# Expert tiles' weights through four raw buffers instead of two, the first four loads requested during the scatters, and ScalarE's rounding moved in two loops

**Profiler page.** How to read it: one execution, slowest core, us unless ns; L and a number is a source line. 1 busy time by engine, 2 the same in 40 slices (tenths; PEclk the granted TensorE clock), 3 DMA queues, 4 the chain that set the end, 5 groups by cost and what they waited for, 6 DMA issues and landing times.

```text
span 1640.3 us, 18388 instructions
## 1 busy us (share of the span) xinstructions
PE 1331.0 (81%) x6484; PEld 1120.6 (68%) x6484; DVE 1060.7 (65%) x1880; ACT 564.5 (34%) x883; POOL 687.4 (42%) x318
## 2 busy tenths in 40 slices
PE   4998897998894788838889889987899888967528
PEld 4897785897782787726767677766677677755416
DVE  7598566498563444447765233589469956995984
ACT  2302212302211666625445435344543444422001
POOL 3320112720005555474003433668447744763552
PEclk9899787799795999969999999999999999977858
DMA  4300011400006788852001322222112222100001
GB/s 167 141 27 13 14 33 46 142 26 1 0 7 213 231 242 247 238 171 68 0 1 58 103 96 78 66 69 78 67 56 84 71 71 71 65 14 26 26 26 39
DMA packets 51947, 130.83 MB, mean 80 GB/s; under 512 B 6400, under 2 KB 29968, under 8 KB 51728
## 3 DMA queue, kind: packets, MB, share of 16 engines
q1 hardware_dynamic: 44016, 111.96, 21.7%
q0 software_dynamic: 4608, 12.59, 2.3%
q10 hardware_dynamic: 3232, 5.11, 0.9%
HBM read 107.35 MB, written 22.28 MB: 79 GB/s over the span
## 4 chain that ended last, share of the span: by engine, by line
PE 43%; DVE 22%; POOL 13%; issue 9%; ACT 6%; DMA 6%; SPq 0%; ACTq 0%; DVEq 0%; POOLq 0%
PE bank L357 13%; PE bank L360 12%; PE bank L361 12%; DMA raw<-in_l1e 5%; POOL w_lo L535 4%; POOL w_lo L493 3%; DVE G L379 3%; POOL VW L379 3%; DVE bank L1941 2%; DVE acc L1965 2%; ACT w_hi L1294 2%; POOL xs L501 2%; DVE F L1965 1%; ACT w_hi L1110 1%; PE bank L678 1%
## 5 line engine op out<-in xcount | busy, mean ns | idle before, releaser
L535 POOL TENSOR_TENSOR w_lo<-raw,w_hi 128x1536 fp32r<-128x1536 f32 x48 | 169.2, 3526 | 268.2 <-ACT w_hi L1294 252.9
L357 PE MATMUL bank<-x_hi,w_hi 128*128 128x512 f32 (+1 forms) x560 | 221.9, 396 | 65.1 <-POOL w_lo L535 37.9
L360 PE MATMUL bank<-x_lo,w_hi 128*128 128x512 f32 (+1 forms) x560 | 214.6, 383 | 0.0
L361 PE MATMUL bank<-x_hi,w_lo 128*128 128x512 f32 (+1 forms) x560 | 213.8, 382 | 0.0
L357 PEld LDWEIGHTS bank<-x_hi,w_hi 128*128 128x128 f32 x560 | 111.0, 198 | 97.4 <-POOL w_lo L535 49.3
L357 PE MATMUL bank<-hid_hi,w_hi 128*128 128x512 f32 x328 | 133.8, 408 | 30.6 <-DVE hid_lo L1896 17.6
L493 POOL TENSOR_TENSOR w_lo<-raw,w_hi 128x1024 fp32r<-128x1024 f32 (+1 forms) x48 | 121.6, 2533 | 86.3 <-ACT w_hi L1110 85.3
L361 PE MATMUL bank<-hid_hi,w_lo 128*128 128x512 f32 x328 | 131.5, 401 | 0.0
L360 PE MATMUL bank<-hid_lo,w_hi 128*128 128x512 f32 x328 | 131.5, 401 | 0.0
L1394 ACT ACTIVATE hid_hi<-bank 128x512 fp32r<-128x512 f32 x96 | 57.4, 598 | 197.0 <-DVE bank L1941 197.0
L361 PEld LDWEIGHTS bank<-x_hi,w_lo 128*128 128x128 f32 x560 | 110.8, 198 | 20.0
(11 more groups left out here) (404 smaller groups left out, 3587.8 us busy)
## 6 DMA issues: line engine op xcount, KB each, us to landing
raw<-in_skill SPq DMA_DIRECT2D x32, 768.0 KB, 4.3
raw<-in_l1e SPq DMA_DIRECT2D x38, 513.0 KB, 4.6
raw<-in_shared SPq DMA_DIRECT2D x16, 768.0 KB, 4.2
base<-xs SPq DMA_DIRECT2D x38, 256.0 KB, 3.5
ys<-F SPq DMA_DIRECT2D x38, 256.0 KB, 5.0
K<-in_l3e SPq DMA_DIRECT2D x16, 512.0 KB, 3.6
raw<-in_l0c SPq DMA_DIRECT2D x12, 512.0 KB, 3.6
raw<-in_qkv SPq DMA_DIRECT2D x8, 768.0 KB, 4.6
```

Source lines behind the costliest of these rows:

```text
L357: i = nc.tensor.matmul(out, sh, mh, start=first, stop=False)
L360: nc.tensor.matmul(out, sh, ml, start=False, stop=False)
L361: return nc.tensor.matmul(out, sl, mh, start=False, stop=last)
L535: nc.gpsimd.tensor_tensor(w_lo[n % W3_SLOTS][:], raw[n % 2][:], w_hi[n % W3_SLOTS][:].bitcast(F32), ALU.subtract).then_inc(w_ready.sem, 1)
```

**Timings so far.**

- measured, median of 3: 1632.66 us (1631.66 to 1633.89)
- the profiled execution: 1642.15 us, span 1640.3 us
- busy over the span: PE 1331.0, PEld 1120.6, DVE 1060.7, ACT 564.5, POOL 687.4 us
- expert weights' loads: 38 of 513.0 KB, median 4.6 us from issue to landing
- expert rows' loads, results' stores: 38 and 38 of 256.0 KB, 3.5 and 5.0 us

**Computes.**

```python
# layer 1: 2048 tokens, D = H = 256, E = 15, K = 3
logits = xt @ router_W + router_b
top_p, top_i = jax.lax.top_k(jax.nn.softmax(logits), K)
cw = zeros(n, E).at[arange(n)[:, None], top_i].set(top_p)
h = relu(einsum('nd,edh->neh', xt, eW1) + eb1)
ye = einsum('neh,ehd->ned', h, eW2) + eb2
x = x + shared(xt) + einsum('ned,ne->nd', ye, cw)
...
# layer 3, conditioning: per batch the shared MLP and two of eight, D = 256, I = 1024
out = gelu(x @ gate_w) * (x @ up_w) @ down_w   # weighted and summed over the three
```

**Patch.** Four raw buffers serve the expert tiles (two of them lie in the tensor `VW`, idle in that stage). The first four loads are requested as soon as the table of tiles is there, ahead of the waits for the zeroing and the scatters; the others as before in the loop, each waiting for the low part of the tile four before it. In ScalarE's loop over expert tiles the rounding of the weights goes behind the relu and rounding of hidden values. In layer 3's first batch ScalarE rounds the next chunk ahead of a tile's gelu; the other batches keep their order.

```diff
-RAW_SLOTS, W_SLOTS, W3_SLOTS = 2, 4, 3
+RAW_SLOTS, RAW1_SLOTS, W_SLOTS, W3_SLOTS = 2, 4, 4, 3
...
+        raw1 = [raw[0][:], raw[1][:], VW[:, 0, 0:CW], VW[:, 1, 0:CW]]
+
+        raw1_turns = (TILES1 + RAW1_SLOTS - RAW_SLOTS) // RAW1_SLOTS
+
+        def raw_turn(g):
+
+            if g < C_L1:
+                return g // RAW_SLOTS + 1
+            return C_L1 // RAW_SLOTS + raw1_turns + (g - C_L1 - TILES1) // RAW_SLOTS + 1
+
+        def raw_at(g):
+
+            j = g - C_L1
+            if 0 <= j < TILES1:
+                i, turn = j % RAW1_SLOTS, j // RAW1_SLOTS + 1
+                return raw1[i], raw_in[i](0, turn + (C_L1 // RAW_SLOTS if i < RAW_SLOTS else 0))
+            return raw[g % RAW_SLOTS][:], raw_in[g % RAW_SLOTS](0, raw_turn(g))
...
             sp.wait_ge(*tab_ready(0, 1))
+
+            def expert_weights(j):
+                e1 = sp.value_load(tab[0:1, 0, j:j + 1], min_val=0, max_val=ROUTED - 1)
+                if j < RAW_SLOTS:
+                    sp.wait_ge(*w_ready(0, C_L1 + j + 1 - RAW_SLOTS))
+                elif j < RAW1_SLOTS:
+                    sp.wait_ge(*wbot_ready(PAIRS - 1, 2))
+                else:
+                    sp.wait_ge(*w_ready(0, C_L1 + j + 1 - RAW1_SLOTS))
+                sp.dma_start(raw1[j % RAW1_SLOTS][:, 0:1024 + KD], A["l1e"][bass.ds(e1, 1)]
+                             ).then_inc(raw_in[j % RAW1_SLOTS].sem, 16)
+
+            for j in range(RAW1_SLOTS):
+                expert_weights(j)
             sp.wait_ge(*zeroed(0, ROUTED))
             sp.wait_ge(*scattered(PAIRS - 1, 2 * NT * TOP1))
             for j in range(TILES1):
-                e1 = sp.value_load(tab[0:1, 0, j:j + 1], min_val=0, max_val=ROUTED - 1)
                 row1 = sp.value_load(tab[0:1, 1, j:j + 1], min_val=0, max_val=ROWS1 - SLOTS1)
                 if j >= 4:
                     sp.wait_ge(*xT1_ready(0, j - 3))
                 sp.dma_start(xt[j % 4], slots1(A["xs"], row1)).then_inc(xt_in[j % 4].sem, 16)
-                chunk(C_L1 + j, A["l1e"][bass.ds(e1, 1)], 1024 + KD)
+                if j >= RAW1_SLOTS:
+                    expert_weights(j)
                 if j >= Y_LAG:
                     store_y(j - Y_LAG)
...
-                if j + 3 < TILES1:
-                    i, g = j + 3, C_L1 + j + 3
-                    if i >= 4:
-                        act.wait_ge(*e1_hi(0, i - 3))
-                    act.wait_ge(*raw_in[g % 2](0, g // 2 + 1))
-                    nc.scalar.activation(eb[:, i % 4, :], raw[g % 2][:, 1024:1024 + KD],
-                                         ACT.Copy).then_inc(eb_ready.sem, 1)
-                    split_hi(g)
                 if 0 <= j + 1 < TILES1:
...
                     nc.scalar.activation(hid_hi[i % 2][:, 0, :], hbank[i % 2][:], ACT.Copy).then_inc(e1_hi.sem, 1)
+                if j + 3 < TILES1:
+                    i, g = j + 3, C_L1 + j + 3
+                    if i >= 4:
+                        act.wait_ge(*e1_hi(0, i - 3))
+                    src, loaded = raw_at(g)
+                    act.wait_ge(*loaded)
+                    nc.scalar.activation(eb[:, i % 4, :], src[:, 1024:1024 + KD],
+                                         ACT.Copy).then_inc(eb_ready.sem, 1)
+                    split_hi(g)
...
+                    next_chunk = i % 2 == 0 and 2 <= n < CHUNKS3 * BATCH
+                    if next_chunk and b == 0:
+                        dense_hi(n)
                     if b < BATCH:
                         act.wait_ge(*g3_ready(0, g + 1))
...
-                    if i % 2 == 0 and 2 <= n < CHUNKS3 * BATCH:
+                    if next_chunk and b > 0:
                         dense_hi(n)
```

More of the change, by code:

```diff
@@ L197, in build @@
         l1w_in = sig("l1w_in", 0, 16)
-        raw_in = [sig(f"raw_in{i}", 0, 16) for i in range(RAW_SLOTS)]
+        raw_in = [sig(f"raw_in{i}", 0, 16) for i in range(RAW1_SLOTS)]
         w_hi_ready = sig("w_hi_ready", 0)
@@ L486, in split @@
                 else:
-                    pool.wait_ge(*raw_in[g % 2](0, g // 2 + 1))
+                    pool.wait_ge(*raw_in[g % 2](0, raw_turn(g)))
                     pool.wait_ge(*w_begun(0, g - 1))
@@ L492, in split @@
                     pool.wait_ge(*w_hi_ready(0, hi_made[0]))
-                nc.gpsimd.tensor_tensor(w_lo[s][:, 0:n], raw[g % 2][:, 0:n], w_hi[s][:, 0:n].bitcast(F32),
+                nc.gpsimd.tensor_tensor(w_lo[s][:, 0:n], raw_at(g)[0][:, 0:n], w_hi[s][:, 0:n].bitcast(F32),
                                         ALU.subtract).then_inc(w_ready.sem, 1)
@@ L1106, in split_hi @@
             def split_hi(g):
-                n = A["widths"][g]
-                act.wait_ge(*raw_in[g % 2](0, g // 2 + 1))
+                n, (src, loaded) = A["widths"][g], raw_at(g)
+                act.wait_ge(*loaded)
                 act.wait_ge(*w_begun(0, g - 1))
-                nc.scalar.activation(w_hi[g % W_SLOTS][:, 0:n], raw[g % 2][:, 0:n], ACT.Copy).then_inc(w_hi_act.sem, 1)
+                nc.scalar.activation(w_hi[g % W_SLOTS][:, 0:n], src[:, 0:n], ACT.Copy).then_inc(w_hi_act.sem, 1)
             for it in range(PAIRS):
@@ L1219, in _ @@
                     nc.scalar.activation(hid_hi[i % 2][:, 0, :], hbank[i % 2][:], ACT.Copy).then_inc(e1_hi.sem, 1)
+                if j + 3 < TILES1:
[3 more added lines that the diff above has]
+                    src, loaded = raw_at(g)
+                    act.wait_ge(*loaded)
+                    nc.scalar.activation(eb[:, i % 4, :], src[:, 1024:1024 + KD],
+                                         ACT.Copy).then_inc(eb_ready.sem, 1)
+                    split_hi(g)
             for c in range(L2_CHUNKS):
                 g = C_L2 + c
-                act.wait_ge(*raw_in[g % 2](0, g // 2 + 1))
+                act.wait_ge(*raw_in[g % 2](0, raw_turn(g)))
                 act.wait_ge(*y1_ready(0, TILES1 - W_SLOTS + c + 1))
@@ L1277, in _ @@
                     elif m >= 6:
-                        act.wait_ge(*raw_in[m - 6](0, CHUNKS // 2 + 1))
+                        act.wait_ge(*raw_in[m - 6](0, raw_turn(CHUNKS)))
                         act.wait_ge(*f2_down(b, 2 * (m - 6) + 2))
@@ L1288, in dense_hi @@
             def dense_hi(n):
-                act.wait_ge(*raw_in[n % 2](0, (CHUNKS + n) // 2 + 1))
+                act.wait_ge(*raw_in[n % 2](0, raw_turn(CHUNKS + n)))
                 if n < W3_SLOTS:
```

**Predicted.** It took both stretches as bound by a loop through the weights' rounding; 22 us (expert stage) plus 14 us (layer 3) made 36, 1632.7 - 36 = 1597 us. The range's upper part meant near 4.0 us a tile; its limits aren't given.

**Outcome.** New time over old: 0.9743, so faster.

The changed kernel takes 1589.64 us (median of 8 runs, 1584.88 to 1592.72) beside 1631.98 us (8 runs, 1626.37 to 1633.89) for the kernel before: ratio 0.9743, 95% interval 0.9724 to 0.9762, 42 us less. Its profiled execution took 1586.76 us (span 1585.0). The two profiled spans differ by 55.3 us, more than the medians, because the profiled execution of before was slow by some 10 us in code that the change doesn't touch: its first scatter of the second pair began at 489.00 us, that of after at 474.05 us, and those of the six experiments at 473.1 to 477.4 us.

The account below looks back on a forecast made before the run.

Parts of the forecast that it names:

- The bound before: the round trip of the buffer: Expert stage: load, ScalarE's rounding, GpSimd's subtraction and next load take some 8.5 us for two buffers; tiles take 4.25 us each.
- The 20 us that the prediction gave to the buffers: Expert stage with four buffers: 0.55 us saved a tile, times 37, about 20 us.
- The pace after: 3.7 us a tile, TensorE and DMA as a joint bound that neither fills: Expert stage: per 4.25 us tile both are busy 3.5 us; neither fills up fully, so 3.7 us a tile.
- The first tile 3 us sooner, against 1 us for contention: 2 us: Expert stage's start: early weights bring the first multiplication about 3 us nearer; loads sharing DMA with zeroing and scatters cost 1 us.
- Layer 3's first batch: ten waits of 1.36 us and one more, 14 us: TensorE's waits for the next chunk's low part should vanish: 1.36 us times 11 chunks, 14 or 15 us.
- The strongest way to the other side: Late scatters, expert tiles DMA-held at 4.25 us, layer 3's gelu and TensorE held up: about 1637 us; chance of slower 0.02.

**Why the prediction was right, and where its parts were off.**

The main cause of the 42 us: in the expert stage a load could only be requested when the buffer's low part had been made, and with two buffers that round trip (3.7 to 5.0 us of load, 1.05 us of ScalarE, 2.4 us of GpSimd, some 8.5 us for two tiles) set 4.25 us a tile. With four buffers, and hidden values rounded ahead of the weights, TensorE sets the pace at 3.38 us, and the stage from the first scatter to the last store is 184.3 us instead of 210.3 us. Both are needed: the four buffers alone brought the stage to 196.6 us, 13.8 of the 26.0 us, and with two buffers and all else changed it was 203.7 us. In layer 3's first batch the earlier rounding takes away TensorE's waits for the next chunk, another 14.3 us.

1. *The bound before: the round trip of the buffer.* Right. With two buffers and all the rest of the change the loop stood in the chain again, and the tiles took 4.19 us each, nearly the 4.26 us of before.

2. *The order of ScalarE in the expert stage.* The prediction gave it no term, and this was its omission. It is worth 9.4 us of the stage with four buffers (11.6 us where the loads are requested late) and some 2.4 us of the tiles' time with two. The 20 us that the prediction gave to the buffers are thus more than the buffers bring by themselves, 13.8 us: the rest needed the order. ScalarE works in its written order: at a load that has not landed the hidden values of two tiles earlier stand behind it, VectorE waits for them, and then TensorE. With the old order ScalarE waited 15.1 us in 90 us for loads; with the same order and the loads requested one tile sooner it waited for none, and the stage fell from 193.8 to 179.0 us. So the order is not good by itself; it tolerates loads that come late. They come late because the SyncE queue that requests them also waits, in its order, for results to store (21.7 us in 90 us with the old order, its only wait there), not because no buffer is free.

3. *The pace after: 3.7 us a tile, TensorE and DMA as a joint bound that neither fills.* TensorE was busy for 80 of 80 us and the DMA engines for 97%, at 308 GB/s; the steady pace is 3.38 us, where 24 multiplications of 0.12 us and the four transposes, 0.44 us in all, make 3.32 us. That would be 37 times 0.87 us, 32 us, where 20 were put down. But the tiles' mean, from the first rounding of hidden values to the last store, is 3.63 us (138.05 us over 38; before 161.73, 4.26), since about 7 us go in one place, the next point. The term held, 23.7 us against 20, because two errors cancelled. The Trainium skill, "DMA: Bandwidth & Descriptors", section "Specifications", puts the limit of HBM for a core at about 358 GB/s; the 308 GB/s here are below it and don't test it.

4. *The hole.* Two intervals of 9.45 and 4.52 us between roundings of hidden values stand among ones of 3.3 to 3.45 us: 7.2 us too much. What stands in it is VectorE's work on the gather's indices, done once, in the fifth tile (start us, length us, work, of the changed kernel):

```profile
538.67 0.59 ACT L1232 ACTIVATE x_hi<-bank 128x512 fp32r<-128x512 f32 x1
538.97 2.32 DVE L1823 CAST fb<-idx 128x48 f32<-128x48 uint32 x1
541.33 0.17 DVE L1824 TENSOR_SCALAR cnt<-cnt 128x14 f32<-128x14 f32 x1
541.53 0.86 DVE L1826 TENSOR_TENSOR acc<-fb,rows 128x672 f32<-128x672 f32 x1
542.43 0.86 DVE L1828 TENSOR_TENSOR acc<-acc,cnt 128x672 f32<-128x672 f32 x1
543.32 0.85 DVE L1829 TENSOR_REDUCE fb<-acc 128x48 f32<-128x672 f32 x1
544.21 1.34 DVE L1830 TENSOR_TENSOR idx<-fb 128x48 uint32<-128x48 f32 x1
545.47 0.68 DVE L1804 TENSOR_TENSOR x_lo<-bank,x_hi 128x512 fp32r<-128x512 f32 x1
546.25 0.55 PE L375 MATMUL bank<-x_hi,w_hi 128*128 128x256 f32 x1 [4.68 <-POOL w_lo L525]
```

`x_lo`, the rows' low part, had its input from 539.26 us on and starts at 545.47 us, behind the index work. TensorE, idle for 4.68 us, goes on at 546.25 us, 0.1 us after `x_lo` ended. The trace names GpSimd's `w_lo` as the wait, and so puts its load into the chain, but that `w_lo`, which ended at 545.49 us, is the next tile's; this tile's, the one before it in GpSimd's order, had ended at 541.25 us. By these times about half of the 6.6 us of index work is itself waiting: the cast and the last addition take 0.18 and 0.21 us where no operation of GpSimd runs beside them, and here 2.32 and 1.34 us (see the last part). That the index work is the cause is read from these times; no run took it away. Before the change the same work took 4.7 us, and the two intervals around it were 4.82 and 5.64 us. That is about 2 us above twice the mean of the others, 4.15 us, but those range from 3.3 to 5.1 us, so the 2 us are uncertain.

5. *The first tile 3 us sooner, against 1 us for contention: 2 us.* Measured from the first scatter to the first rounding of hidden values, 48.6 us became 46.3 us, 2.3 us sooner. Only 1.1 us of that is due to the early loads: with the loads requested late it is 47.4 us. They win 3.6 us between the last scatter's landing and that rounding and lose 2.5 us, because the scatters land later beside them; the prediction had 3 and 1 us. The whole time doesn't show it: ratio to before 0.9742 without and 0.9743 with the early requests. With two buffers, and so only two loads requested early, the scatters lost less and the first rounding came at 44.4 us; two early loads look better than four there, by one trace.

6. *Layer 3's first batch: ten waits of 1.36 us and one more, 14 us.* Right in mechanism and size. The trace gives 14.3 us, and with ScalarE's old order put back there alone it is 15.0 us more by the trace and 16 us by the times. TensorE is busy for 80 of 80 us there, and what was gained was not given back: from the next batch to the end it is 636.7 us in both.

7. *The strongest way to the other side: the scatters delayed, DMA holding the stage at 4.25 us a tile, ScalarE's gelu late.* The first came, with 2.5 us; not the others: the DMA engines rose from 243 to 308 GB/s (560 to 640 us of each trace), and no wait of TensorE for the gelu's chain appears.

The sum was 36 us and the measured 42 us; the two stretches hold 40.3 us. The size came near partly by luck: in the expert stage a pace put too slow and a hole that was not foreseen cancelled, and ScalarE's order, without which the four buffers bring 13.8 us, had no term.

**What to carry to other kernels.**

Before counting what more buffers bring, work out the round trip of one buffer over their number, and then what ends last when it is gone: here TensorE's own 28 multiplications and transposes a tile. Look next at the order in which each engine works: an engine that waits for a load holds up everything written behind it, so either put the urgent work ahead of the wait or request the load sooner. Both cured it here; the second had the shorter stage in the trace, 179.0 against 184.3 us, while the two kernels' times don't tell them apart. And a faster loop makes side work visible that the slow one had hidden: beside the index work on VectorE about 7 us are lost in the fast loop, and in the slow one some 2 us, within the scatter of its tiles.

**What the runs showed of the hardware.**

VectorE's small cast of 48 columns took 0.18 us before the change and 2.32 us in the changed kernel. There it ran from 538.97 to 541.29 us, inside and to the end of a subtraction of GpSimd:

```profile
538.85 2.40 POOL L525 TENSOR_TENSOR w_lo<-VW,w_hi 128x1024 fp32r<-128x1024 f32 x1 [0.91 <-ACT w_hi L1142]
```

In four other kernels, each with a part of the change taken back or moved, it took 0.18 us and ran beside no operation of GpSimd; in two more it took 2.32 us and had begun 0.12 or 0.13 us after one (with the first loads requested late at 540.70 us, the subtraction at 540.57 us; with ScalarE's old order in layer 3 at 538.80 and 538.68 us).

The last addition of the index work, of 48 columns too, took 0.21 us in the three of these eight kernels in which it ran beside no operation of GpSimd. In the five in which it began inside a subtraction, the kernel before among them, it took 1.34 to 1.65 us and ended 0.06 or 0.07 us after the subtraction. The multiplication of 672 columns took 0.86 us in five of them and 2.89 to 2.91 us in the three in which it began inside a subtraction. In the changed kernel it began first, at 542.43 us; there it kept its 0.86 us and the subtraction took 2.89 us instead of 2.40 us:

```profile
542.60 2.89 POOL L525 TENSOR_TENSOR w_lo<-raw,w_hi 128x1024 fp32r<-128x1024 f32 x1 [1.35 <-ACT w_hi L1142]
```

And in the kernel with ScalarE's old order and loads requested one tile sooner:

```profile
538.03 2.69 POOL L525 TENSOR_TENSOR w_lo<-raw,w_hi 128x1024 fp32r<-128x1024 f32 x1 [0.92 <-ACT w_hi L1142]
538.53 2.91 DVE L1828 TENSOR_TENSOR acc<-acc,cnt 128x672 f32<-128x672 f32 x1
542.36 0.21 DVE L1830 TENSOR_TENSOR idx<-fb 128x48 uint32<-128x48 f32 x1
```

Not every operation of VectorE waits: the reduction took 0.85 us beside a subtraction and without one, and `x_lo`, which reads a bank and one tile, took 0.69 us in the 34 tiles of the changed kernel in which it lay wholly inside a subtraction, and 0.68 to 0.69 us in the kernel before beside none. The Trainium skill, "SBUF — State Buffer", section "SBUF: two separate sides", says that a VectorE operation in a two-port mode, or one with two inputs in SBUF against a GpSimd operation that reads SBUF, shares one pair of ports with GpSimd as an exclusive lock, held for the whole instruction by whichever starts first. The multiplication and the addition have two inputs in SBUF, and the traces agree; the mode of the cast is not in the trace, its times fit.

TensorE's clock fell in the hole: it was granted 0.99 of full speed from 540 to 545 us, with TensorE busy for 1.57 us of it, and 0.50 (1.2 of 2.4 GHz) from 545 to 550 us, where a multiplication of 256 columns started every 0.214 us (11 steps from 546.60 to 548.95 us) instead of every 0.120 us (14 steps from 539.29 to 540.97 us). The idle time is thus paid a second time, in the interval of 4.52 us. The Trainium skill, "TensorE: Matmul & The Clock Gate", section "Wait — 56ns, not 53.3ns?", gives start to start as columns over 1.2 GHz at the lower clock, by estimate 0.213 us here, and the trace agrees; at the higher one it gives columns over 2.4 GHz and some 2.5 ns, by estimate 0.109 us here, and the trace has 0.120 us, which decides.
